# A Mamba-style block on one core: GpSimd's multiply of the state by C, split into single states

## The chip, the cores and the metric

The kernel runs on one core of a Trainium2 chip. Five engines work side by side and are tied together by semaphores only: TensorE (PE, with its weight loads as PEld), VectorE (DVE), ScalarE (ACT), GpSimd (POOL) and SyncE (SP), which issues the transfers. The metric is the device time of the whole program in microseconds (us); the kernel before takes 2199.79 us, the median of 3 runs from 2198.55 to 2200.21.

## The reference, cut to what matters

The program normalises x, runs a state-space layer over it and adds the result, and then does the same with a feed-forward layer. Almost all of the time goes with the scan of the first layer. For each of 2 sequences of 4096 tokens there are 512 channels, and each channel has 16 states:

```python
def step(h, inp):
    dA_, u_, C_ = inp
    h = dA_ * h + u_
    y = jnp.sum(h * C_[:, None, :], axis=-1)
    return (h, y)
```

`dA` is an exponential of a time step, `u` is built from B and the layer's input, and C has one value for each token and state. The sum over states (`y`) is then gated by another branch and projected out.

## The kernel before, in words

Channels lie on the 128 partitions and tokens along the free dimension. The 8192 tokens are cut into 16 chunks of 512 (`TC`). In a chunk there are 4 blocks of 128 channels (`KE`, index m) and in a block 16 states, which are handled as 8 pairs (`NP`, index i). So there are 16 x 4 x 8 = 512 steps, and step p is one pair of states of one block of one chunk. A pair has a slot of the buffer `ring`, which has 7 slots of 2 x 512 columns. One after another these things happen to a pair:

- ScalarE writes the decay `dA` of each state, an exponential of 512 columns (line 931), into one of three PSUM banks, `psum_da`. For 2 pairs of each 8 (`PE_PAIRS`) it goes into the ring instead.
- GpSimd makes `u` for both states in one multiply of 1024 columns (`make_u`, line 1628), into the ring. For the `PE_PAIRS` TensorE makes it in PSUM (line 601).
- VectorE scans each state over the 512 tokens (line 1254), from the last value of the chunk before, which `state` keeps. The result h goes to the ring.
- h is multiplied by C. For 8 of 32 pairs (`DVE_PAIRS`) VectorE does this itself, state by state (lines 1261 and 1262). For the other 24 GpSimd does it, both states in one multiply of 1024 columns, in place in the ring (`make_p`, line 1635). Before that VectorE has saved the last column of both states with one `tensor_reduce` of two columns (line 1266), which is also what tells GpSimd to start.
- TensorE turns the product and adds it up over the states in `psum_y`, with 4 transposes of 128 columns for each state (`add_up`, line 617). After the 8 pairs of a block VectorE gates the sum (line 1276).

Each engine takes its work in the order of its program. The loop over steps is written out by hand: at step s GpSimd does `make_u(s + 2)` and then `make_p(s)`. Everything else (projections, the feed-forward layer of the chunk before, the factors B and C of the next chunk with their turn by sine and cosine on GpSimd, lines 1642 to 1715) is slotted into the steps by the tables of numbers above `block_kernel`, which give the step at which each engine does it. B and C are brought to all partitions by transfers from HBM (`bcb`), with a semaphore `s_piece` for each state.

Counting semaphores tie this: `s_scan` counts scans, `s_state` the saved last columns, `s_p_pool` and `s_p_dve` finished products, `s_y` pairs that are added up. The lists `p_done` and `state_done` hold the count that each step has to wait for. A slot of the ring comes free by `s_y`. A bank of `psum_da` comes free by the scan, or by VectorE's own multiply where the scan wrote into the bank.

Of the kernel before, what the change touches and what calls it, by code (L numbers as in the profile page):

```python
# [8 lines left out]
ALU = mybir.AluOpType  # L9
ACT = mybir.ActivationFunctionType  # L10
AX = mybir.AxisListType.X

P = 128
TC = 512
# [7 lines left out]
DVE_PAIRS = ((4,), (1, 6), (3, 5, 6), (1, 6))  # L22
# [59 lines left out]
def block_kernel(nc, x, w_in, w_x, w_dt, b_dt, a_log, bc_bias, bc_norm, freqs, d_skip, w_out,  # L82
# [4 lines left out]
    KE = E // P  # L87
    NS = a_log.shape[2]
    NF = NS // 2
    NP = NS // 2  # L90
# [11 lines left out]
    RING = 7  # L102
# [12 lines left out]
    with ExitStack() as ctx:  # L115
# [72 lines left out]
        bcb = sb("bcb", [P, NS, 2, TC])  # L188
# [9 lines left out]
        ring = sb("ring", [P, RING, 2, TC])  # L198
        state = sb("state", [P, KE, NS])
# [27 lines left out]
        s_piece = [semaphore(f"s_piece{n}") for n in range(NS)]  # L227
# [102 lines left out]
        for p in range(NCH * STEPS):  # L330
            if p % NP in DVE_PAIRS[p // NP % KE]:
                n_dve += 2
                p_done.append((s_p_dve, n_dve))
            else:
                n_pool += 1
                p_done.append((s_p_pool, n_pool))

        def wait_dt(w, k):
# [4 lines left out]

        state_done, n_state = [], 0
        for p in range(NCH * STEPS):
            n_state += p % NP not in DVE_PAIRS[p // NP % KE]
            state_done.append((s_state, n_state))

        def u_by_pe(k, i):
# [13 lines left out]
        def on_dve(p):  # L363
            return p % NP in DVE_PAIRS[p // NP % KE]
# [105 lines left out]
        def tensor_program(e):  # L470
# [134 lines left out]
            def add_up(c, m, i):  # L605
                k = KE * c + m
                p = k * NP + i
                if i == 0:
                    wait_wq(w, k + 1)
                    w.wait_ge(s_gate, k)  # L610
                    for j in range(NJ):
                        e.matmul(psum_y[:, j * P:(j + 1) * P], qs_sb[:, m % 2, j * P:(j + 1) * P], ident[:, :],
                                 start=j == 0, stop=False, is_transpose=True, skip_group_check=True)
                w.wait_ge(*p_done[p])
                for a in range(2):
                    for j in range(NJ):
                        ins = e.matmul(psum_y[:, j * P:(j + 1) * P], ring[:, p % RING, a, j * P:(j + 1) * P],  # L617
                                       ident[:, :], start=False, stop=i == NP - 1, is_transpose=True,
                                       skip_group_check=True)
                ins.then_inc(s_y, 1)  # L620
# [585 lines left out]
        def vector_program(e):  # L1206
# [31 lines left out]
            def scan_pair(c, m, i):  # L1238
                p = (KE * c + m) * NP + i
                n0, rs, dve = 2 * i, p % RING, on_dve(p)  # L1240
                for a in range(2):
                    n = n0 + a
                    w.wait_ge(s_da, 2 * p + a + 1)
                    if i in PE_PAIRS:
                        w.wait_ge(s_u_pe, u_by_pe(KE * c + m, i))
                    else:
                        w.wait_ge(s_u, u_by_pool(KE * c + m, i))
                    if not first(c):
                        after_read(f"lq{m}", c)
                    in0, in1 = da_bank(p, a)[:, :], ring[:, rs, a, :]  # L1250
                    if i in PE_PAIRS:
                        in0, in1 = in1, in0
                    dst = da_bank(p, a)[:, :] if dve else ring[:, rs, a, :]
                    e.tensor_tensor_scan(dst, in0, in1, 0.0 if first(c) else state[:, m, n:n + 1], ALU.mult,  # L1254
                                         ALU.add).then_inc(s_scan, 1)
                    if dve:
                        w.wait_ge(s_scan, 2 * p + a + 1)
                        if a == 0:
                            w.wait_ge(s_piece[n0], 16 * (c + 1))
                            w.wait_ge(s_piece[n0 + 1], 16 * (c + 1))  # L1260
                        e.tensor_copy(state[:, m, n:n + 1], da_bank(p, a)[:, TC - 1:TC])
                        e.tensor_tensor(ring[:, rs, a, :], da_bank(p, a)[:, :], bcb[:, n, 1, :], ALU.mult).then_inc(  # L1262
                            s_p_dve, 1)
                if not dve:
                    w.wait_ge(s_scan, 2 * p + 2)
                    e.tensor_reduce(state[:, m, n0:n0 + 2], ring[:, rs, :, TC - 1:TC], AX, ALU.add).then_inc(s_state, 1)  # L1266

            def gate(c, m):
                k = KE * c + m
# [35 lines left out]
            def make_q(c, m):  # L1305
# [13 lines left out]
                else:  # L1319
# [1 line left out]
                    w.wait_ge(s_blast, c)  # L1321
                    w.wait_ge(s_blast_in, 32 * N_PE * c)
                    w.wait_ge(s_scan, 2 * (k - KE + 1) * NP)
                    w.wait_ge(s_state, sum(not on_dve(p) for p in range((k - KE + 1) * NP)))
                    w.wait_ge(s_p_dve, sum(2 * on_dve(p) for p in range((k - KE + 1) * NP)))
                    step(e.tensor_scalar(late[:, :], ps[:, 0:1], xp_last[:, (c - 1) % 2, m:m + 1], None, ALU.mult))
                    after_step()
# [278 lines left out]
        def gpsimd_program(e):  # L1606
# [22 lines left out]

            def make_p(p):  # L1630
                c, i = p // STEPS, p % NP
                w.wait_ge(*state_done[p])
                w.wait_ge(s_piece[2 * i], 16 * (c + 1))
                w.wait_ge(s_piece[2 * i + 1], 16 * (c + 1))
                e.tensor_tensor(ring[:, p % RING, :, :], ring[:, p % RING, :, :], bcb[:, 2 * i:2 * i + 2, 1, :],  # L1635
                                ALU.mult).then_inc(s_p_pool, 1)

            def norm_bc(c):
                wait_read(w, "ssm", c)
# [165 lines left out]
```

## Time and profile before

| | |
|---|---|
| median of 3 runs | 2199.79 us |
| the profiled execution | 2201.9 us |
| its span, first to last instruction | 2200.1 us |
| PE busy | 1979.2 us (90%) |
| PEld busy | 1639.7 us (75%) |
| DVE busy | 1869.2 us (85%) |
| ACT busy | 1744.5 us (79%) |
| POOL busy | 1918.3 us (87%) |
| mean granted TensorE clock | 0.979 |

Busy time is the time in which an engine has an instruction under way, and a matmul's end is modelled, so that 90% of PE is not 90% of its peak. The sum of the five is far above one span because the engines overlap. The chain that ended last gives POOL 32%, PE 23%, DVE 19%, ACT 17% and issue 7% of the span.

### The profile page before, as it was taken

The page shows a single profiled execution, that of the slowest core. Times are in us where ns is not written, and L with a number is a line of the kernel's source. Part 1 is how long each engine was busy: PE and PEld are TensorE (multiplying, and loading weights), DVE is VectorE, ACT ScalarE, POOL GpSimd, SP SyncE. Part 2 cuts the span into 40 slices and gives each one's busy share as a digit, 9 for nine tenths or more (in the row PEclk, how much of TensorE's full clock was granted, in tenths as well). Part 3 has the DMA queues.
Part 4 walks back from the last instruction along what each step waited for, and adds up shares of the span by engine and source line. Part 5 has one row for each costly group of instructions (what it writes and reads, how often), then busy time and mean ns, then how long its engine had stood idle before and what let it go on. Part 6 is the DMA issues. An engine that isn't in the chain of part 4 may idle for free.

```text
span 2200.1 us, 35148 instructions
## 1 busy us (share of the span) xinstructions
PE 1979.2 (90%) x12514; PEld 1639.7 (75%) x12514; DVE 1869.2 (85%) x3161; ACT 1744.5 (79%) x3449; POOL 1918.3 (87%) x1204
## 2 busy tenths in 40 slices
PE   4686999999999999999999999999999999999887
PEld 2556687777868778786877878677787877778776
DVE  4878899898988989898897989989898998989871
ACT  4475797878888787887879788787888878788666
POOL 0699999898998989899898989989898998989960
PEclk8798999999999999999999999999999999999999
DMA  2304022040402204040220403013040310404000
GB/s 84 145 1 155 1 81 85 1 165 1 145 20 70 96 1 164 1 145 20 68 97 1 164 1 144 21 29 137 1 145 20 115 51 10 155 1 145 20 1 20
DMA packets 76159, 150.03 MB, mean 68 GB/s; under 512 B 16209, under 2 KB 42321, under 8 KB 75729
## 3 DMA queue, kind: packets, MB, share of 16 engines
q1 hardware_dynamic: 75984, 147.81, 19.5%
q8 instruction: 98, 1.61, 0.3%
q14 instruction: 77, 0.62, 0.1%
HBM read 138.34 MB, written 9.44 MB: 67 GB/s over the span
## 4 chain that ended last, share of the span: by engine, by line
POOL 32%; PE 23%; DVE 19%; ACT 17%; issue 7%; SPq 0%; DMA 0%; POOLq 0%; DVEq 0%; ACTq 0%
POOL ring L1628 17%; POOL ring L1635 13%; DVE ring L1254 10%; PE psum_y L617 5%; PE psum_f L498 5%; DVE psum_da L1254 3%; PE psum_f L632 3%; PE psum_da L601 2%; ACT dt L1015 2%; ACT psum_da L931 2%; ACT ring L931 2%; PE psum_f L671 2%; DVE ring L1262 1%; PE psum_f L485 1%; PE psum_f L539 1%
## 5 line engine op out<-in xcount | busy, mean ns | idle before, releaser
L1635 POOL TENSOR_TENSOR ring<-ring,bcb 128x1024 f32<-128x1024 f32 x384 | 906.9, 2368 | 123.9 <-DVE state L1266 121.9
L1628 POOL TENSOR_TENSOR ring<-ws_sb,bcb 128x1024 f32<-128x1024 f32 x384 | 908.7, 2373 | 9.9 <-DMA bcb<-rows 9.9
L931 ACT ACTIVATE psum_da<-dt,a_sb 128x512 f32<-128x512 f32 x768 | 514.6, 685 | 195.0 <-DVE ring L1254 148.1
L1254 DVE TENSOR_TENSOR_SCAN ring<-psum_da,state,ring 128x512 f32<-128x512 f32 x476 | 584.0, 1268 | 61.7 <-ACT psum_da L931 56.6
L617 PE MATMUL psum_y<-ident,ring 128*128 128x128 f32 x4096 | 529.0, 275 | 62.0 <-POOL ring L1635 61.7
L617 PEld LDWEIGHTS psum_y<-ident,ring 128*128 128x128 f32 x4096 | 467.3, 142 | 148.5 <-POOL ring L1635 104.4
L1254 DVE TENSOR_TENSOR_SCAN ring<-ring,state,psum_da 128x512 f32<-128x512 f32 x196 | 239.9, 1266 | 25.7 <-ACT ring L931 20.0
L1254 DVE TENSOR_TENSOR_SCAN psum_da<-psum_da,state,ring 128x512 f32<-128x512 f32 x196 | 251.3, 1282 | 4.6 <-POOL ring L1628 4.6
L661 PE MATMUL psum_f<-h_t,w_sb 128*128 128x256 f32 x1000 | 232.0, 382 | 11.0 <-DVE oms L1294 6.0
L671 PE MATMUL psum_f<-w_sb,wide 128*128 128x257 f32 x960 | 220.0, 382 | 0.4 <-issue 0.4
L661 PEld LDWEIGHTS psum_f<-h_t,w_sb 128*128 128x128 f32 x1000 | 183.8, 190 | 47.5 <-issue 10.6
L671 PEld LDWEIGHTS psum_f<-w_sb,wide 128*128 128x128 f32 x960 | 178.1, 190 | 26.0 <-issue 2.8
L1262 DVE TENSOR_TENSOR ring<-psum_da,bcb 128x512 f32<-128x512 f32 x256 | 174.4, 681 | 0.0
L931 ACT ACTIVATE ring<-dt,a_sb 128x512 f32<-128x512 f32 x256 | 170.1, 715 | 0.4
L601 PE MATMUL psum_da<-bcb,yg 128*128 128x128 f32 x1024 | 136.2, 285 | 16.5 <-DVE ring L1262 15.6
L601 PE MATMUL psum_da<-bcb,h_t 128*128 128x128 f32 x1024 | 131.7, 284 | 19.6 <-DVE ring L1254 16.5
L601 PEld LDWEIGHTS psum_da<-bcb,h_t 128*128 128x128 f32 x1024 | 127.9, 200 | 22.4 <-issue 17.0
L601 PEld LDWEIGHTS psum_da<-bcb,yg 128*128 128x128 f32 x1024 | 126.5, 198 | 23.2 <-DVE ring L1262 19.9
L507 PE MATMUL psum_f<-w_in_sb,xn_t 128*128 128x512 f32 x256 | 123.4, 605 | 17.0 <-ACT zs L975 16.2
L1071 ACT ACTIVATE wide<-psum_f,b_sb 128x256 f32<-128x256 f32 x240 | 97.9, 466 | 34.4 <-PE psum_f L681 18.7
L498 PE MATMUL psum_f<-xn_t,w_in_sb 128*128 128x512 f32 x256 | 120.1, 605 | 0.8 <-ACT xn_t L983 0.8
L632 PE MATMUL psum_f<-w_out_sb,yg 128*128 128x256 f32 x512 | 118.4, 385 | 0.9 <-ACT yg L969 0.7
(232 smaller groups left out, 3077.2 us busy)
## 6 DMA issues: line engine op xcount, KB each, us to landing
bcb<-rows SPq DMA_DIRECT2D x192, 512.0 KB, 6.0
bcb<-rows SPq DMA_DIRECT2D x64, 256.0 KB, 3.7
x_in<-x SPq DMA_DIRECT2D x17, 512.0 KB, 5.3
x<-x SPq DMA_DIRECT2D x15, 512.0 KB, 3.9
out<-x SPq DMA_DIRECT2D x15, 512.0 KB, 2.9
w_sb<-w SPq DMA_DIRECT2D x2, 1024.0 KB, 8.5
w_in_sb<-w_in SPq DMA_DIRECT2D x1, 1024.0 KB, 5.4
rows<-rows_sb SPq DMA_DIRECT2D x16, 64.0 KB, 1.6
```

The lines of the kernel that those rows point to most:

```text
L498: ins = e.matmul(ps[:, :], w_in_sb[:, i, m * P:(m + 1) * P], xn_t[:, i, :], start=i == 0, stop=i == KD - 1)
L507: ins = e.matmul(ps[:, :], xn_t[:, i, j * P:(j + 1) * P], w_in_sb[:, i, E:2 * E], start=i == 0, stop=i == KD - 1)
L601: ins = e.matmul(da_bank(p, a)[:, j * P:(j + 1) * P], w_turned[m][:, j * P:(j + 1) * P], bcb[:, 2 * i + a, 0, j * P:(j + 1) * P], start=Tr ...
L617: ins = e.matmul(psum_y[:, j * P:(j + 1) * P], ring[:, p % RING, a, j * P:(j + 1) * P], ident[:, :], start=False, stop=i == NP - 1, is_tra ...
L632: ins = e.matmul(ps[:, j % 2 * DM:(j % 2 + 1) * DM], yg[:, m, j * P:(j + 1) * P], w_out_sb[:, m, :], start=m == 0, stop=m == KE - 1)
L661: ins = e.matmul(ps[:, a * HALF:(a + 1) * HALF], w1_sb[:, i, m * P:(m + 1) * P], h_t[:, i, half * HALF:(half + 1) * HALF], start=i == 0, s ...
L671: ins = e.matmul(banks[j][:, 0:DM + 1], hidden_of(c, half)[:, m, j * P:(j + 1) * P], w2_sb[:, m, :], start=m == 0, stop=m == KH - 1, skip_ ...
L931: e.activation(dst, dt_of(c, m), ACT.Exp, scale=a_sb[:, m, 2 * i + a:2 * i + a + 1]).then_inc(s_da, 1)
L1254: e.tensor_tensor_scan(dst, in0, in1, 0.0 if first(c) else state[:, m, n:n + 1], ALU.mult, ALU.add).then_inc(s_scan, 1)
L1262: e.tensor_tensor(ring[:, rs, a, :], da_bank(p, a)[:, :], bcb[:, n, 1, :], ALU.mult).then_inc(s_p_dve, 1)
L1628: e.tensor_tensor(ring[:, p % RING, :, :], wb, bcb[:, 2 * i:2 * i + 2, 0, :], ALU.mult).then_inc(s_u, 1)
L1635: e.tensor_tensor(ring[:, p % RING, :, :], ring[:, p % RING, :, :], bcb[:, 2 * i:2 * i + 2, 1, :], ALU.mult).then_inc(s_p_pool, 1)
```

## The change

GpSimd's `make_p` becomes two multiplies of 512 columns, one for each state, and each waits for its own count of `s_state` and its own piece of C. VectorE saves the last column of each state with a copy of its own, right behind that state's scan and behind a wait for that scan. TensorE waits before the 4 transposes of each state, where it waited once for the pair. The counts of `s_state` and `s_p_pool` go up by two for a pair.

```diff
@@ p_done
-                n_pool += 1
+                n_pool += 2
@@ state_done
-            n_state += p % NP not in DVE_PAIRS[p // NP % KE]
+            n_state += 2 * (p % NP not in DVE_PAIRS[p // NP % KE])
@@ add_up
-                w.wait_ge(*p_done[p])
                 for a in range(2):
+                    w.wait_ge(p_done[p][0], p_done[p][1] - 1 + a)
@@ scan_pair
-                if not dve:
-                    w.wait_ge(s_scan, 2 * p + 2)
-                    e.tensor_reduce(state[:, m, n0:n0 + 2], ring[:, rs, :, TC - 1:TC], AX, ALU.add).then_inc(s_state, 1)
+                    else:
+                        w.wait_ge(s_scan, 2 * p + a + 1)
+                        e.tensor_copy(state[:, m, n:n + 1], ring[:, rs, a, TC - 1:TC]).then_inc(s_state, 1)
@@ make_q
-                    w.wait_ge(s_state, sum(not on_dve(p) for p in range((k - KE + 1) * NP)))
+                    w.wait_ge(s_state, sum(2 * (not on_dve(p)) for p in range((k - KE + 1) * NP)))
@@ make_p
-                w.wait_ge(*state_done[p])
-                w.wait_ge(s_piece[2 * i], 16 * (c + 1))
-                w.wait_ge(s_piece[2 * i + 1], 16 * (c + 1))
-                e.tensor_tensor(ring[:, p % RING, :, :], ring[:, p % RING, :, :], bcb[:, 2 * i:2 * i + 2, 1, :],
-                                ALU.mult).then_inc(s_p_pool, 1)
+                for a in range(2):
+                    w.wait_ge(s_state, state_done[p][1] - 1 + a)
+                    w.wait_ge(s_piece[2 * i + a], 16 * (c + 1))
+                    e.tensor_tensor(ring[:, p % RING, a, :], ring[:, p % RING, a, :], bcb[:, 2 * i + a, 1, :],
+                                    ALU.mult).then_inc(s_p_pool, 1)
```

GpSimd's own order, at its first steps of the first chunk (- is before, + is now, the rest stands in both; line 1628 makes u, line 1635 multiplies by C):

```order
 L1628 TENSOR_TENSOR ring<-ws_sb,bcb 128x1024 [waits s_piece3,s_piece2]
 L1628 TENSOR_TENSOR ring<-ws_sb,bcb 128x1024 [waits s_piece5,s_piece4]
-L1635 TENSOR_TENSOR ring<-ring,bcb 128x1024 [waits s_state] x2
+L1635 TENSOR_TENSOR ring<-ring,bcb 128x512 [waits s_state] x4
 L1628 TENSOR_TENSOR ring<-ws_sb,bcb 128x1024 [waits s_piece9,s_piece8]
-L1635 TENSOR_TENSOR ring<-ring,bcb 128x1024 [waits s_state]
+L1635 TENSOR_TENSOR ring<-ring,bcb 128x512 [waits s_state] x2
```

Each multiply by C has become two of half the width, and both wait for VectorE. The multiplies for u stand where they stood, at their old width.

VectorE's order in the middle of a later chunk (line 1254 is the scan, 1266 the saving of the last column, 1303 other work of the step):

```order
 L1254 SCALAR_TENSOR_TENSOR ring<-psum_da,state,ring 128x512 [waits s_u,s_da]
-L1254 SCALAR_TENSOR_TENSOR ring<-psum_da,state,ring 128x512 [waits s_da]
-L1266 TENSOR_REDUCE state<-ring 128x2 [waits s_scan]
-L1254 SCALAR_TENSOR_TENSOR ring<-psum_da,state,ring 128x512 [waits s_u,s_da]
-L1254 SCALAR_TENSOR_TENSOR ring<-psum_da,state,ring 128x512 [waits s_da]
-L1266 TENSOR_REDUCE state<-ring 128x2 [waits s_scan]
+L1266 COPY state<-ring 128x1 [waits s_scan]
+L1254 SCALAR_TENSOR_TENSOR ring<-psum_da,state,ring 128x512 [waits s_da]
+L1266 COPY state<-ring 128x1 [waits s_scan]
+L1254 SCALAR_TENSOR_TENSOR ring<-psum_da,state,ring 128x512 [waits s_u,s_da]
+L1266 COPY state<-ring 128x1 [waits s_scan]
+L1254 SCALAR_TENSOR_TENSOR ring<-psum_da,state,ring 128x512 [waits s_da]
```

The second scan of a pair stood right behind the first. Now a copy that waits for the first scan stands between them.

TensorE's order at one pair, between two pieces of other work (lines 485 and 586):

```order
 L485 MATMUL psum_f<-ident,stage 128x128 x3
-L617 MATMUL psum_y<-ident,ring 128x128 [waits s_p_dve]
-L617 MATMUL psum_y<-ident,ring 128x128 x7
+L617 MATMUL psum_y<-ident,ring 128x128 x4
+L617 MATMUL psum_y<-ident,ring 128x128 [waits s_p_dve]
+L617 MATMUL psum_y<-ident,ring 128x128 x3
 L586 MATMUL psum_f<-lam_q,dt_t 128x128 [waits s_read0]
```

The eight transposes are the same and stand in the same place. The wait ahead of the first has become one ahead of the first and one ahead of the fifth.

## Rows read from the trace of the kernel before

**Rows 1.** Page, costliest groups: line, engine, out<-in, shapes, count | busy us, mean ns | idle before.
```profile
L1635 POOL TENSOR_TENSOR ring<-ring,bcb 128x1024 f32<-128x1024 f32 x384 | 906.9, 2368 | 123.9 <-DVE state L1266 121.9
L1628 POOL TENSOR_TENSOR ring<-ws_sb,bcb 128x1024 f32<-128x1024 f32 x384 | 908.7, 2373 | 9.9 <-DMA bcb<-rows 9.9
```

**Rows 2.** Busy time in three stretches of one chunk: stretch and length in us, then each engine.
```profile
1078.00:1130.00 52.00, 48.16 (x351) 43.34 (x350) 48.51 (x81) 43.02 (x94) 51.79 (x24) 1.00 0.46 157
1130.00:1147.00 17.00, 15.78 (x89) 11.57 (x86) 16.36 (x31) 11.86 (x23) 17.00 (x8) 1.00 0.17 54
1147.00:1207.00 60.00, 57.80 (x352) 46.24 (x351) 46.08 (x78) 54.38 (x102) 51.89 (x47) 1.00 0.01 1
```

**Rows 3.** Chain that ended last, shares by line from 1078 to 1130 us.
```profile
by line: POOL ring L1628 49.4%; POOL ring L1635 33.0%; issue 16.3%; DVE ring L1254 2.4%; POOL bc_sq L1715 0.5%; POOLq L79 0.3%; DVEq L79 0.0%
```

**Rows 4.** The same chain in order of time, 1127 to 1136 us: start, length, what.
```profile
1127.22 2.33 POOL ring L1628
...
1129.64 2.35 DVE ring L1254 x2
...
1132.72 2.32 DVE ring L1254 x2
...
1135.14 1.23 DVE ring L1254
```

**Rows 5.** The same chain, four of its pieces from 1152 to 1204 us.
```profile
1158.42 5.18 PE psum_f L498 x12
...
1171.13 2.35 DVE ring L1254 x2
...
1177.48 2.79 ACT dt L1015 x4
...
1203.63 0.31 POOL rope_a L1703
```

**Rows 6.** Line 1635 alone in the three stretches: POOL busy (count), clock, DMA.
```profile
1078.00:1130.00 52.00, 26.56 (x12) 1.00 0.46 157
1130.00:1147.00 17.00, 8.98 (x4) 1.00 0.17 54
1147.00:1207.00 60.00, 21.22 (x9) 1.00 0.01 1
```

**Rows 7.** Line 1266 alone in the three stretches: DVE busy (count), clock, DMA.
```profile
1078.00:1130.00 52.00, 1.71 (x11) 1.00 0.46 157
...
1147.00:1207.00 60.00, 1.40 (x10) 1.00 0.01 1
```

**Rows 8.** POOL in order of time: start, duration, line, operation, [idle before].
```profile
1065.04 2.36 POOL L1635 TENSOR_TENSOR ring<-ring,bcb 128x1024 f32<-128x1024 f32 x1
1067.36 2.36 POOL L1628 TENSOR_TENSOR ring<-ws_sb,bcb 128x1024 f32<-128x1024 f32 x1
...
1075.46 0.31 POOL L1703 TENSOR_TENSOR rope_a<-bc,sc 128x64 f32<-128x64 f32 x1 [0.80 <-ACT sc L1087]
1075.73 0.31 POOL L1704 TENSOR_TENSOR rope_b<-bc,sc 128x64 f32<-128x64 f32 x1
```

**Rows 9.** POOL groups of 128 columns: count | busy us, mean ns.
```profile
L1655 POOL TENSOR_TENSOR bc<-bc,bc_norm_sb 128x128 f32<-128x128 f32 x16 | 7.4, 461 | 1.3
...
L1645 POOL TENSOR_TENSOR bc_sq<-bc 128x128 f32<-128x128 f32 x16 | 6.4, 400 | 1.3
```

**Rows 10.** DVE in order of time, a pair that GpSimd multiplies: two scans, saved column, next work.
```profile
1086.46 2.45 DVE L1254 TENSOR_TENSOR_SCAN ring<-psum_da,state,ring 128x512 f32<-128x512 f32 x2
...
1088.94 0.15 DVE L1266 TENSOR_REDUCE state<-ring 128x2 f32<-128x2 f32 x1
1089.02 0.69 DVE L1276 TENSOR_TENSOR gated<-psum_y,zs 128x512 f32<-128x512 f32 x1
```

**Rows 11.** The scan's durations: count, min/median/max ns.
```profile
L1254 DVE TENSOR_TENSOR_SCAN ring<-psum_da,state,ring x476: 1249/1260/1285, 204.7 to 2126.3; 128x512 f32<-128x512 f32 x159
```

**Rows 12.** Who waited for whom over the whole span: us in total, times, longest.
```profile
POOL ring L1635 <- DVE state L1266: 121.9, 56, 4.7
PEld psum_y L617 <- POOL ring L1635: 104.4, 86, 4.0
```

**Rows 13.** VectorE's copy of one column at line 1310: min/median/max ns.
```profile
L1310 DVE COPY xp_last<-xs_sb x64: 143/145/155, 66.8 to 2079.7; 128x1 f32<-128x1 f32 x64
```

## The prediction, made before the changed kernel had run

> **What bounds the kernel now.** I read the page's costliest groups first. GpSimd has two kinds of large instruction, 384 of 2368 ns and 384 of 2373 ns [rows 1]: 1815.6 of its 1918.3 busy us. The change splits the first kind. It idles only 123.9 us before that kind and 9.9 us before the other, so it is close to being the bound over the whole span, and the next question is where in a chunk it really is.
>
> For that I took one chunk, 129 us from 1078 to 1207, and cut it where the chain of waits changes engine. From 1078 to 1130 GpSimd is busy 51.79 of 52 us [rows 2], and the chain is GpSimd nearly alone: 49.4% and 33.0% at its two lines, and GpSimd is busy through the 16.3% "issue" as well, as its 51.79 us show [rows 2, 3]. VectorE has 3.5 us idle here. I call this stage A. At 1129.6 the chain passes to VectorE and runs through its scans until about 1136, then through ScalarE and TensorE [rows 4]; until 1147 VectorE is busy 16.36 of 17 us [rows 2]: stage B. From 1147 to 1207 the chain is mostly TensorE and ScalarE (projections, step sizes, sines), with only short visits to a scan, and GpSimd meets it again at 1203.63, where it has waited for the sines [rows 5]. VectorE is busy 46.08 of 60 us and GpSimd 51.89 [rows 2]: stage C. The other chunks repeat this; there are 16.
>
> **GpSimd's half multiply.** No multiply of 512 columns stands in the trace, so I place it by its neighbours. What counts is the distance from start to start. At 1024 columns it is 1067.36 - 1065.04 = 2.32 us, though one lasts 2.36: they overlap by some 0.05. At 64 columns it is 1075.73 - 1075.46 = 0.27 us [rows 8]. The slope is (2.32 - 0.27) / 960 = 2.135 ns a column, so 512 columns cost 0.27 + 448 x 0.002135 = 1.23 us, and two of them 2.45: 0.13 us more than one of 1024. From the durations at 128 columns, 400 and 461 ns [rows 9], and 2368 at 1024, the same line gives 1243 and 1278 ns for 512, less 50 of overlap, so that the split costs 0.07 to 0.14 us. I take 0.12, near the upper of these, since line 1655 reads a broadcast operand and waits, as a row nearer to this one. The bounds are 0 (nothing excludes that a single run of 512 columns is walked a little faster than two) and 0.24 (if the two do not overlap at all: 2 x 1.28 - 2.32). Over 384 pairs that is 46 us of GpSimd's time, and 9% of it at most could hide in its idle time. On the path it is 12 pairs in stage A [rows 6]: 12 x 0.12 = 1.4 us a chunk. The 4 and 9 pairs of stages B and C run beside VectorE's scans, and beside TensorE and ScalarE.
>
> The Trainium skill ("GPSIMD Engine Reference", 3.1 Elementwise) gives 4497 ns for a two-input multiply or add of 2048 columns. Set beside this kernel's 2368 for 1024, that makes a dearer start of each instruction: as an estimate from that page, 512 columns would take 2368 - 1065 = 1303 ns, the split would cost 0.19 us, and the forecast below would be 13 us higher. The rows at 64 and 128 columns speak against it, and I go by them.
>
> **VectorE's copy and its wait.** Before, the two scans overlap in the pipeline: from the first scan's start at 1086.46 to the work behind the pair at 1089.02 there are 2.56 us, with the reduction starting 0.03 after the scans end and the next instruction 0.08 after the reduction starts [rows 10]. Now each half is a scan of 1.26 to 1.27 us [rows 11], 0.03 until the copy starts, and 0.08 until the next may start: 1.38, twice 2.76. That is 0.20 us more a pair. The copy itself costs the same as the reduction it replaces (145 ns at line 1310 [rows 13], 155 for the reduction: 1.71 us for 11 [rows 7]); what is lost is the overlap of the scans, which the wait for the first scan forbids. The bounds are 0.12 (if the next scan starts right when the copy does, 2 x 1.30 less 2.48) and 0.28 (if it waits for the whole copy, 145 instead of 80 ns, twice, and less for the one in place). Behind the new wait stand, on VectorE, the second scan and all that follows; ScalarE waits for that scan to get a bank back.
>
> In stage A the 11 pairs [rows 7] add 11 x 0.20 = 2.2 us to VectorE, which has 3.5 idle and is given another 1.4 by GpSimd's own lengthening: it is covered. Were that cover gone, A would cost 2.2 instead of 1.4. In stage B two whole pairs and the first scan of a third are on the chain [rows 4], in the neighbouring chunks up to four: 3 x 0.20 = 0.6. In stage C the chain visits the scans of a pair, once here [rows 5], and single scans: 0.3.
>
> **TensorE's wait, and what the split gives back.** The second half of a product is ready as late as the whole was; the first 4 of 8 transposes can run before. So TensorE is through with a pair half a microsecond sooner after GpSimd ends it. Nothing waits longer there: what is queued behind the second wait (the next fill of a bank, u made by TensorE) stood behind the whole wait before. It waits for GpSimd 86 times for 104.4 us as a weight load [rows 12], nearly all where GpSimd is the bound and TensorE's own lead is worth nothing. GpSimd waits for VectorE's saved column 56 times, 3.5 times a chunk [rows 12]; there it may start on the first state 1.2 us sooner, and is done about 0.9 sooner, since VectorE is 0.2 later. In the chunk that I followed those waits all lie in stage C, and the chain takes none of them: stage A starts from the sines. I take nothing for it, and give it a rival.
>
> **The sum.** 1.4 + 0.6 + 0.3 = 2.3 us a chunk, 15.5 chunks' worth (the last has no chunk behind it): 36 us. Against the profiled execution of 2201.9 us that makes 2238; it stands 2 us above the median of 2199.8, so the forecast for a median is **2236 us**, 1.6% slower. With the low ends (0.04 GpSimd, 0.12 VectorE) the chunk is 0.5 + 0.5 = 1.0 us, so 2215; with 0.20 for both 3.3 us, so 2251.
>
> **The rivals.**
> Rival 1, faster: the earlier first half decides. Each of the 56 waits of GpSimd before line 1635 ends work 0.9 us sooner: 56 x 0.9 = 50 us against the 36 spent, so 2200 - 14 = 2186. It needs more than 40 of the 56 on the path; that is its turning point. For it speaks that 121.9 us of idle stand just there [rows 1, 12]; against it that the chain enters GpSimd in this chunk from the sines, and that in stage C TensorE is busy 57.80 of 60 us [rows 2].
> Rival 2, VectorE becomes the bound everywhere: every pair pays, 384 x 0.20 = 77 us, so 2277. For it: 16.36 of 17 us in B, and small slack in A, spread over many short waits. Against it: 14 us idle in C.
> Rival 3, hidden anyway: the halves cost GpSimd nothing in sum (bound 0), VectorE's extra fits in its idle time and B shrinks by the sooner first half: 2200.
> Rival 4, lock: VectorE's copy from SBUF to SBUF cannot run beside a GpSimd instruction and waits for its end. GpSimd is busy 87% of the time with instructions of 1.2 or 2.4 us, so the mean wait is about 0.8 us, and 768 copies make 600 us: 2800. Against it: line 1310 is such a copy, of one column, and of 64 none took over 155 ns [rows 13]. The Trainium skill ("SBUF — State Buffer", Who interferes with whom) names the copy as an instruction that can take the ports shared with GpSimd, and the reduction as one that never does. By that rule this change would be the costly kind; the 64 copies speak against it at one column.
>
> **How the numbers follow.** This kernel's measurement can tell 0.2%, about 4.4 us, from no change. The forecast case, slower by 10 to 55 us, has 0.66; rival 2 has 0.10, rival 4 has 0.01, rival 3 has 0.08 and rival 1 has 0.15. Of the forecast case all is slower. So slower has 0.77, the same 0.08, faster 0.15. The range has to leave out at most 0.2: from 2200, which leaves out rival 1's part, to 2266, which leaves out the far end of rival 2.
>
> **What the profile will show.** Line 1635 with 768 instructions of 1.25 to 1.29 us, about 46 us more busy time in all; a mean above 1.30 would say that the page's figure holds. Line 1266 as 768 copies near 150 ns; ones of over 0.5 us would be rival 4. Scan starts of a pair 1.38 us apart instead of 1.19. GpSimd idle before line 1635 falls below 121.9 us though the span grows. The chain's stage A longer by some 1.4 us a chunk, and the period of a chunk 131.3 us instead of 129. The forecast is wrong if the chain, once stage A has more and shorter links, goes over to VectorE in A as well (then 2250 to 2277), or if the waits in stage C turn out to carry the start of the sines (then 2200 and less).

## The result: 65 us slower

The changed kernel takes 2265.15 us, the median of 3 runs (2264.55 to 2268.15), against 2199.79 before: a ratio of 1.0295, with an interval from 1.0272 to 1.0319. The forecast was 2236 with a range of 2200 to 2266. So the direction was right and the time lies at the upper end of the range. Of the 65 us I had accounted for 36.

The page of the changed kernel, its engines first (busy us, share, instructions) and the chain that ended last:

```profile
span 2262.8 us, 35948 instructions
...
PE 2012.9 (89%) x12514; PEld 1660.5 (73%) x12514; DVE 1930.6 (85%) x3545; ACT 1746.4 (77%) x3449; POOL 1971.8 (87%) x1588
...
DVE 38%; ACT 24%; PE 17%; POOL 13%; issue 7%; SPq 0%; DMA 0%; DVEq 0%; POOLq 0%; ACTq 0%
...
L1635 POOL TENSOR_TENSOR ring<-ring,bcb 128x512 f32<-128x512 f32 x768 | 965.4, 1285 | 119.3 <-DVE state L1266 114.1
...
L1266 DVE COPY state<-ring 128x1 f32<-128x1 f32 x768 | 118.2, 154 | 26.4
```

GpSimd has 53.5 us more to do and VectorE 61.4. The shares of busy time are the same as before, 87% and 85%. What has turned over is the chain: GpSimd had 32% of it and VectorE 19%, and now VectorE has 38% and GpSimd 13%. GpSimd's idle time before line 1635 has hardly shrunk, from 123.9 [rows 1] to 119.3 us, though it may start half a pair sooner.

The busy time in the three stages of one chunk (stretch and length, then PE, PEld, DVE, ACT and POOL busy with their counts):

```profile
1107.00:1160.00 53.00, 48.84 (x349) 43.22 (x348) 50.00 (x92) 43.45 (x95) 53.00 (x35) 1.00 0.45 153
1160.00:1178.00 18.00, 16.51 (x94) 12.35 (x93) 17.55 (x35) 12.07 (x23) 18.00 (x12) 1.00 0.17 55
1178.00:1238.00 60.00, 57.44 (x346) 45.42 (x346) 47.08 (x85) 53.74 (x101) 52.75 (x56) 1.00 0.01 1
```

Against [rows 2] stages A and B are each about 1 us longer. This is the chunk that the prediction followed, and it is an unusual one, at the change from the first sequence to the second. Before, its period was 128.0 us where the others nearly all had 129.1, and VectorE idled 3.5 of 52 us in its stage A. In an ordinary chunk of the kernel before, VectorE idles half as much there:

```profile
561.00:613.00 52.00, 47.56 (x342) 42.53 (x341) 50.26 (x86) 42.39 (x93) 51.79 (x26) 1.00 0.43 153
```

The chain through stage A of an ordinary chunk, by line, first in the kernel before (561 to 613 us) and then in the changed kernel (706 to 758 us), shows what the chunk that was followed does not show:

```profile
by line: POOL ring L1628 49.4%; POOL ring L1635 35.4%; issue 13.8%; DVE ring L1254 2.5%; POOL b_cols L1711 0.6%; POOL bc_sq L1715 0.5%; POOLq L79 0.3%; DVEq L79 0.0%
```

```profile
by line: DVE ring L1254 49.7%; DVE psum_da L1254 9.3%; issue 6.7%; PE psum_f L681 4.0%; DVE ring L1262 3.7%; DVE state L1266 3.6%; DVE ws_sb L1303 2.6%; DVE qs_sb L1315 2.5%; DVE psum_f L1347 2.5%; DVE lam_w L1290 2.0%; ACT wide L960 1.9%; 
```

Taken over the same 52 us of each of the 14 chunks, the chain through stage A was never VectorE's before: it was GpSimd's in eleven chunks and ran through several engines in three. In the changed kernel it is VectorE's in nine, GpSimd's in four and mixed in one. The chunk that was followed is one of the four, with 42.0% and 36.7% at GpSimd's two lines from 1107 to 1160 us.

A chunk's period is read from one GpSimd instruction that stands once in each, line 1664 (start, duration, line):

```profile
697.64 0.24 POOL L1664 TENSOR_TENSOR ang<-cum_sb,freq_sb 128x32 f32<-128x32 f32 x1 [0.58 <-DVE cum_sb L1438]
...
829.64 0.24 POOL L1664 TENSOR_TENSOR ang<-cum_sb,freq_sb 128x32 f32<-128x32 f32 x1 [0.60 <-DVE cum_sb L1438]
...
963.44 0.24 POOL L1664 TENSOR_TENSOR ang<-cum_sb,freq_sb 128x32 f32<-128x32 f32 x1 [0.61 <-DVE cum_sb L1438]
...
1098.37 0.24 POOL L1664 TENSOR_TENSOR ang<-cum_sb,freq_sb 128x32 f32<-128x32 f32 x1 [0.59 <-DVE cum_sb L1438]
```

The three periods are 132.00, 133.80 and 134.93 us. Before they were 129.1 us nearly throughout. Of the 14 periods of the changed kernel behind the first, which is short, one is 132.0, eleven lie between 133.5 and 134.9, and two, at the change from one sequence to the other and at the start, are 130.4 and 130.6. A cost that comes with each instruction would be the same in every chunk. So there are two things: a steady one of about 3 us and one that comes and goes, 1.5 to 3 us.

What comes and goes is TensorE's clock. In the chunk of 134.93 us, TensorE alone (stretch and length, busy, granted clock, DMA):

```profile
1016.00:1024.00 8.00, 5.45 (x30) 1.00 0.00 0
1024.00:1030.00 6.00, 5.16 (x24) 0.51 0.32 103
1030.00:1036.00 6.00, 6.00 (x30) 0.92 0.22 72
```

Its work there in order of time (start, duration, line, the idle time before it):

```profile
1022.66 0.66 PE L617 MATMUL psum_y<-ident,ring 128*128 128x128 f32 x4 [0.57 <-POOL ring L1635]
1024.85 2.09 PE L575 MATMUL psum_f<-lam_w,dt_t 128*128 128x128 f32 x8 [1.52 <-DVE x L1355]
1026.73 1.91 PE L617 MATMUL psum_y<-ident,ring 128*128 128x128 f32 x8
1028.43 3.15 PE L601 MATMUL psum_da<-bcb,h_t 128*128 128x128 f32 x16
```

TensorE was busy 5.45 of 8 us, in pieces between waits for GpSimd and one of 1.52 us for VectorE's line 1355. Then the granted clock is 0.51, which is its lower level of 1.2 GHz for almost the whole stretch. The 16 matmuls of line 601, which make u for a pair, take 3.15 us; at 1.00 they take 1.95. The scan of that pair waits for them (VectorE, same chunk):

```profile
1031.69 1.28 DVE L1254 TENSOR_TENSOR_SCAN ring<-ring,state,psum_da 128x512 f32<-128x512 f32 x1 [3.13 <-PE psum_da L601]
```

And the list of waits over the whole span (us, times, longest):

```profile
DVE ring L1254 <- PE psum_da L601: 26.3, 16, 3.1
```

In the kernel before that wait was 4.3 us in all, in 7 times. There the clock fell in this place in one chunk only, of 130.8 us; it fell once more at the border of the chunks of 131.1 and 131.5 us, 60 to 70 us away from this place. (One expectation below speaks of 12 of 15 chunks in the changed kernel; by the periods it is eleven of 14. Another gives the kernel before two such chunks; in this place it is one.)

What has grown ahead of this place is TensorE's wait for line 1355, as VectorE comes to it later. Over the whole span, before and then after (us, times, longest):

```profile
PE psum_f L575 <- DVE x L1355: 9.2, 13, 1.0
```

```profile
PE psum_f L575 <- DVE x L1355: 20.3, 13, 1.9
```

### The profile page after: what moved, and what is told of

It is laid out like the page before. It is cut to its first block, busy times and chain, and to the rows that moved or that the text cites. A ratio compares the mean times of both kernels' runs of the same rounds, so it can differ in the third digit from the quotient of the medians.

```text
span 2262.8 us, 35948 instructions
## 1 busy us (share of the span) xinstructions
PE 2012.9 (89%) x12514; PEld 1660.5 (73%) x12514; DVE 1930.6 (85%) x3545; ACT 1746.4 (77%) x3449; POOL 1971.8 (87%) x1588
## 4 chain that ended last, share of the span: by engine, by line
DVE 38%; ACT 24%; PE 17%; POOL 13%; issue 7%; SPq 0%; DMA 0%; DVEq 0%; POOLq 0%; ACTq 0%
DVE ring L1254 22%; POOL ring L1635 6%; POOL ring L1628 6%; DVE psum_da L1254 5%; PE psum_da L601 3%; PE psum_f L498 3%; ACT psum_da L931 3%; DVE ring L1262 2%; ACT ring L931 2%; PE psum_y L617 2%; ACT dt L1015 2%; DVE state L1266 2%; ACT junk L850 1%; ACT x_in L828 1%; PE psum_f L507 1%
## 5 line engine op out<-in xcount | busy, mean ns | idle before, releaser
L1635 POOL TENSOR_TENSOR ring<-ring,bcb 128x512 f32<-128x512 f32 x768 | 965.4, 1285 | 119.3 <-DVE state L1266 114.1
L1254 DVE TENSOR_TENSOR_SCAN ring<-psum_da,state,ring 128x512 f32<-128x512 f32 x476 | 607.3, 1276 | 51.7 <-ACT psum_da L931 49.9
L617 PE MATMUL psum_y<-ident,ring 128*128 128x128 f32 x4096 | 546.9, 278 | 47.6 <-POOL ring L1635 47.2
L617 PEld LDWEIGHTS psum_y<-ident,ring 128*128 128x128 f32 x4096 | 475.0, 144 | 142.3 <-POOL ring L1635 90.7
L1254 DVE TENSOR_TENSOR_SCAN ring<-ring,state,psum_da 128x512 f32<-128x512 f32 x196 | 249.4, 1273 | 41.7 <-PE psum_da L601 26.0
L601 PE MATMUL psum_da<-bcb,h_t 128*128 128x128 f32 x1024 | 137.6, 291 | 26.8 <-DVE ring L1254 19.4
L601 PEld LDWEIGHTS psum_da<-bcb,h_t 128*128 128x128 f32 x1024 | 133.8, 208 | 29.9 <-issue 19.3
L507 PE MATMUL psum_f<-w_in_sb,xn_t 128*128 128x512 f32 x256 | 122.5, 601 | 21.4 <-ACT zs L975 19.5
L1266 DVE COPY state<-ring 128x1 f32<-128x1 f32 x768 | 118.2, 154 | 26.4
```

Of the source, the lines that this page charges most:

```text
L507: ins = e.matmul(ps[:, :], xn_t[:, i, j * P:(j + 1) * P], w_in_sb[:, i, E:2 * E], start=i == 0, stop=i == KD - 1)
L601: ins = e.matmul(da_bank(p, a)[:, j * P:(j + 1) * P], w_turned[m][:, j * P:(j + 1) * P], bcb[:, 2 * i + a, 0, j * P:(j + 1) * P], start=Tr ...
L1266: e.tensor_copy(state[:, m, n:n + 1], ring[:, rs, a, TC - 1:TC]).then_inc(s_state, 1)
L1635: e.tensor_tensor(ring[:, p % RING, a, :], ring[:, p % RING, a, :], bcb[:, 2 * i + a, 1, :], ALU.mult).then_inc(s_p_pool, 1)
```

## The experiments

The first four ran on one chip, against its 2201.6 us before; the next four against 2200.8; the last three against 2201.7. All differences below are taken within their own group, where nothing else is said. The changed kernel itself ran in none of the three; its 65 us are those of the result. The edits are cut to the lines that matter; the kernels that split only some part have them behind a condition on the pair, and their lines stand some 6 to 20 further down than in the changed kernel.

**GpSimd's and TensorE's part alone.** VectorE as before; TensorE waits for each state as in the changed kernel.

```diff
-                e.tensor_tensor(ring[:, p % RING, :, :], ring[:, p % RING, :, :], bcb[:, 2 * i:2 * i + 2, 1, :],
-                                ALU.mult).then_inc(s_p_pool, 1)
+                for a in range(2):
+                    e.tensor_tensor(ring[:, p % RING, a, :], ring[:, p % RING, a, :], bcb[:, 2 * i + a, 1, :],
+                                    ALU.mult).then_inc(s_p_pool, 1)
```

> The GpSimd and TensorE part of the change alone: two multiplies of 512 columns and a TensorE wait for each state, while VectorE keeps its one reduction behind both scans. In the changed kernel GpSimd's two halves start 2.47 us before the next instruction, where one multiply took 2.32 to 2.33, so a pair costs GpSimd 0.14 us more. Theory A (VectorE has become the bound and its 0.21 us a pair is nearly the whole of the 65 us): GpSimd's part by itself shows only in stage A, 12 x 0.14 = 1.7 us a chunk, 15 to 30 us in all, 2215 to 2230. Theory B (GpSimd's more expensive halves are the main cost): 45 to 60 us, 2245 to 2260.

Measured 2218.3 us, 16.7 more (ratio 1.0071, 1.0054 to 1.0088). That is the low end of theory A. Its chunks take 130.4 us, 1.3 more than before, and the forecast's term for GpSimd was 1.4. The clock falls in none of them in the place named above. GpSimd's own time in the changed kernel is this (start, duration):

```profile
1111.96 2.38 POOL L1628 TENSOR_TENSOR ring<-ws_sb,bcb 128x1024 f32<-128x1024 f32 x1
1114.28 2.53 POOL L1635 TENSOR_TENSOR ring<-ring,bcb 128x512 f32<-128x512 f32 x2
1116.74 2.38 POOL L1628 TENSOR_TENSOR ring<-ws_sb,bcb 128x1024 f32<-128x1024 f32 x1
```

From the first half's start to the next instruction's there are 2.46 us, against 2.32 from the start of the line 1628 ahead of it: the split costs 0.14, where I had taken 0.12.

**VectorE's part alone.** GpSimd and TensorE as before.

```diff
-                if not dve:
-                    w.wait_ge(s_scan, 2 * p + 2)
-                    e.tensor_reduce(state[:, m, n0:n0 + 2], ring[:, rs, :, TC - 1:TC], AX, ALU.add).then_inc(s_state, 1)
+                    else:
+                        w.wait_ge(s_scan, 2 * p + a + 1)
+                        e.tensor_copy(state[:, m, n:n + 1], ring[:, rs, a, TC - 1:TC]).then_inc(s_state, 1)
```

> VectorE's part alone: a wait and a copy behind each scan, while GpSimd keeps one multiply of 1024 columns behind both copies and TensorE waits once. VectorE pays 0.21 us a pair, 24 pairs a chunk. Theory A: 24 x 0.21 x 16 = 80 us at most, most of it visible, 45 to 70 us, 2245 to 2270. Theory B: VectorE's addition is covered by its idle time in two of the three stages, 10 to 20 us, 2210 to 2220.

Measured 2256.7 us, 55 more (1.0247, 1.0232 to 1.0262): theory A. GpSimd's instructions are untouched here, and it idles 178.7 us for VectorE. This part alone brings the clock drops too: VectorE's scans wait 21.4 us for line 601's u, 15 times.

**Both copies behind both scans.** Everything else as in the changed kernel.

```diff
-                    else:
-                        w.wait_ge(s_scan, 2 * p + a + 1)
-                        e.tensor_copy(state[:, m, n:n + 1], ring[:, rs, a, TC - 1:TC]).then_inc(s_state, 1)
+                if not dve:
+                    for a in range(2):
+                        w.wait_ge(s_scan, 2 * p + a + 1)
+                        e.tensor_copy(state[:, m, n0 + a:n0 + a + 1], ring[:, rs, a, TC - 1:TC]).then_inc(s_state, 1)
```

> As the changed kernel, but VectorE runs both scans back to back and then the two copies, so that the overlap of the two scans is kept and the change costs VectorE one more small instruction, about 0.07 us a pair, 27 us over all. GpSimd starts as late as before the change. Theory A: the loss of the overlap is most of the 65 us, so this takes about 25 to 40 us over the kernel before, 2225 to 2240. Theory B (GpSimd's halves cost it): 2250 to 2265 as in the changed kernel.

Measured 2216.0 us, 14.4 more (1.0062, 1.0047 to 1.0077). It is below both expectations: the copies add nothing that can be seen to the 16.7 us of GpSimd's and TensorE's part, and that part is what is left. The chain through stage A is GpSimd's again (565 to 617 us; lines 1642 and 1650 are its multiplies for u and by C), and TensorE's wait for line 1355 (1369 here) is 4.5 us:

```profile
by line: POOL ring L1642 47.5%; POOL ring L1650 44.8%; issue 8.7%; POOLq L79 0.2%
```

The clock doesn't fall in the place named above in any chunk. VectorE in the changed kernel, and then in this one, where lines 1264, 1277 and 1369 are the scan, the copy and other work (start, duration):

```profile
1115.57 1.28 DVE L1254 TENSOR_TENSOR_SCAN ring<-psum_da,state,ring 128x512 f32<-128x512 f32 x1
1116.88 0.15 DVE L1266 COPY state<-ring 128x1 f32<-128x1 f32 x1
1116.95 1.27 DVE L1254 TENSOR_TENSOR_SCAN ring<-psum_da,state,ring 128x512 f32<-128x512 f32 x1
1118.26 0.15 DVE L1266 COPY state<-ring 128x1 f32<-128x1 f32 x1
1118.34 0.69 DVE L1276 TENSOR_TENSOR gated<-psum_y,zs 128x512 f32<-128x512 f32 x1
```

```profile
1098.34 2.45 DVE L1264 TENSOR_TENSOR_SCAN ring<-ring,state,psum_da 128x512 f32<-128x512 f32 x2
1100.71 0.27 DVE L1277 COPY state<-ring 128x1 f32<-128x1 f32 x2
1100.90 0.86 DVE L1369 SCALAR_TENSOR_TENSOR x<-psum_f,rstd_last,x 128x256 f32<-128x256 f32 x2
```

In the changed kernel a pair takes 1118.34 - 1115.57 = 2.77 us. With the copies behind it takes 1100.90 - 1098.34 = 2.56, as long as with the one reduction [rows 10]: the first copy starts 0.08 us before the recorded end of the two scans (1098.34 + 2.45), as the scan that it waits for is the one before the last. The 0.21 us come from a wait for the scan just issued, with the next scan behind that wait.

**TensorE waits once for a pair.** Else the changed kernel.

```diff
+                w.wait_ge(*p_done[p])
                 for a in range(2):
-                    w.wait_ge(p_done[p][0], p_done[p][1] - 1 + a)
```

> As the changed kernel, but TensorE waits once for a pair, as before. Both theories: TensorE's second wait costs nothing, and its earlier first half gives next to nothing, so 2262 to 2270. If the second wait itself were a cost, this one would be faster than 2260; if the earlier start was worth something, slower than 2272.

Measured 2253.0 us, 51.4 more (1.023, 1.0215 to 1.0246). So TensorE's second wait looked like a cost of 12 us (14 with each kernel against its own group), which both theories had ruled out. The wait of VectorE for line 601's u is 13.6 us here, against 26.3, and the clock falls in the place named above in five chunks, against eleven. That put me on the clock; whether the wait or the clock costs these 12 us was open until the last group.

**The split only in stages A and B, and only in stage C.** The function says for a pair whether GpSimd and VectorE split it; the second kernel has `not (...)` around the condition. TensorE waits once for each pair that is not split. For a split pair it waits for each state, as in the changed kernel: the two expectations say one wait throughout, and that is not what ran.

```diff
-            return not on_dve(p)
+            return not on_dve(p) and (p % 32 >= 23 or p % 32 <= 6)
```

> GpSimd's and VectorE's split only for the pairs of stages A and B (steps 23 to 31 and 0 to 6 of each 32, 13 pairs a chunk), the other pairs as before; TensorE waits once for a pair throughout. Theory C (VectorE is near its bound where GpSimd is, so its 0.21 us a pair counts in A and B only): 13 x 0.21 = 2.7 us a chunk, nearly all of the 52 us that the whole split costs with one TensorE wait, 2240 to 2253. Theory D (VectorE's addition counts everywhere, in C by the passages of the chain through its scans): 13/24 of it, 2225 to 2232.

> The complement: the split only for the 11 pairs of stage C (steps 7 to 22 of each 32), TensorE waits once. Theory C: covered by VectorE's idle time there, and GpSimd's earlier start may even give a little, 2195 to 2206. Theory D: 11/24 of the 52 us, 2218 to 2228.

Measured 2236.0 us, 35 more (1.0155, 1.014 to 1.017), for the first, and 2216.7, 16 more (1.0067, 1.005 to 1.0083), for the second. The two add up to 51. That the whole split with one wait of TensorE costs 51 too says nothing, since these two kernels have both waits; with both, the whole split costs 65. Both totals miss theory C (40 to 53 and nothing) and theory D (28 and 24). The periods are clearer, since the drops of the clock are in them too: with the split in A and B the chunks without a drop take 130.7 us and those with one 132.4, and with the split in C nearly all take 130.3. So the steady part is 1.6 us a chunk for 13 pairs and 1.2 for 11, nearly in proportion to their number as theory D has it, and together as much as the 2.9 of the changed kernel. The drops go with the pairs of A and B: they come in eight chunks there, and in one with the split in C. The second kernel's chain through stage A is GpSimd's in nearly every chunk, as before, with 49.3% and 35.4% at its two lines in an ordinary one. So its 1.2 us are lost elsewhere, and the chain through stage C shows where. Before and then in the changed kernel, in the chunk that was followed (shares of 60 us by line):

```profile
by line: PE psum_f L498 11.5%; PE psum_y L617 7.3%; PE psum_f L632 6.2%; DVE ring L1254 6.0%; ACT ring L931 5.5%; ACT psum_da L931 5.4%; ACT dt L1015 4.6%; POOL ring L1628 3.9%; PE psum_f L539 3.7%; issue 3.6%; ACT x_in L828 3.5%; ACT wide 
```

```profile
by line: DVE ring L1254 17.7%; PE psum_f L498 6.2%; DVE psum_da L1254 6.0%; issue 5.9%; ACT ring L931 5.5%; ACT dt L1015 4.6%; POOL ring L1628 3.9%; ACT x_in L828 3.5%; ACT wide L1080 3.3%; ACT psum_da L931 3.3%; ACT junk L850 3.2%; DVE rin
```

VectorE's scans into the ring have gone from 6.0% to 17.7% of the stage. In an ordinary chunk they have gone from 6.1% (630 to 690 us) to 18.6% (775 to 835 us), and to 18.6% as well with the split in C only. No run has VectorE's copies alone in stage C. That it is they, and not GpSimd's halves, rests on two others: VectorE's part alone (filled, see below) has the same 18.6% there, and the kernel with both copies behind both scans, which has the halves, 11.9%. So VectorE's 14 us of idle time in stage C, or 12 in an ordinary chunk, don't hide its pairs there. The idle time of VectorE there is lumped (in the chunk that was followed, nearly all of it lies in six pieces of 1.4 to 2.5 us, five of them waits for ScalarE), and between the lumps stand rows of pairs, each 0.21 us longer.

**Filling TensorE's idle time.** The changed kernel, with the four matmuls of line 586 for m = 2 issued three times in each chunk instead of once. They compute the same values into the same bank. The trace shows each as two instructions, so that 8 become 24, and TensorE has 1.8 us more to do.

```diff
-                for j in range(NJ):
+                for j in list(range(NJ)) * (3 if m == 2 else 1):
                     ins = e.matmul(ps[:, j * P:(j + 1) * P], dt_t[:, j, m * P:(m + 1) * P], lam_q[:, j, :],
                                    start=True, stop=True)
```

> The changed kernel with TensorE's matmuls of line 586 for m = 2 issued three times instead of once in each chunk (the same values into the same bank), 2 us of work more in a place where TensorE idles in small pieces for GpSimd and VectorE. In the changed kernel the granted clock drops to 0.50 right behind that place in 12 of 15 chunks, u of TensorE comes late, and such a chunk takes 133.5 to 134.9 us instead of 132.0. Theory E (the drop is the consequence of this idle time and costs 1.5 us a chunk): the drop goes, 2242 to 2250. Rival: the drop comes from elsewhere or the lateness of u has another cause, and the additional work changes nothing or costs up to 2 us a chunk, 2262 to 2295.

> The kernel before with the same repeated matmuls. Its clock drops in 2 of 15 chunks only, which take 131 us instead of 129.1. Theory E: the 2 or 3 drops go and the added work is hidden, 2194 to 2200. Rival: TensorE's 2 us are not hidden, 2200 to 2232.

The changed kernel filled takes 2241.3 us, 40.4 more than before (1.018, 1.0165 to 1.0195), and so 24 less than the changed kernel (25 with each against its own group), with more work in it; that is 1 us below the range of theory E. The kernel before, filled, takes 2200.0 (0.9995, 0.9986 to 1.0004): the repeated work is hidden, and there is nothing to win. TensorE in the filled changed kernel (stretch and length, busy, granted clock):

```profile
1010.00:1016.00 6.00, 5.40 (x36) 1.00 0.00 0
1016.00:1022.00 6.00, 4.97 (x43) 1.00 0.26 87
```

The same in order of time:

```profile
1011.75 2.84 PE L586 MATMUL psum_f<-lam_q,dt_t 128*128 128x128 f32 x24
...
1018.22 1.16 PE L575 MATMUL psum_f<-lam_w,dt_t 128*128 128x128 f32 x8 [1.03 <-DVE x L1355]
...
1020.09 1.95 PE L601 MATMUL psum_da<-bcb,h_t 128*128 128x128 f32 x16
```

And the scan of VectorE that uses that u:

```profile
1022.15 1.28 DVE L1254 TENSOR_TENSOR_SCAN ring<-ring,state,psum_da 128x512 f32<-128x512 f32 x1 [0.21 <-PE psum_da L601]
```

The wait for line 1355 is still there with 1.03 us, but the clock stays at 1.00, line 601 takes 1.95 us and VectorE waits 0.21 instead of 3.13. The periods are 132.0 to 132.4 us in all chunks but the two that are short in the changed kernel too, at 130.4 and 130.6.

**As many additional matmuls in another place**, for m = 0, where TensorE is busy anyway.

```diff
-                for j in list(range(NJ)) * (3 if m == 2 else 1):
+                for j in list(range(NJ)) * (3 if m == 0 else 1):
```

> A control for the filled kernels: the changed kernel with as many additional matmuls of line 586, but for m = 0, some 7 steps sooner in the chunk, where TensorE has other work. Theory E (what the filling did is to close the idle time right before the drop): the drops stay, 2262 to 2270, or more by up to 1 us a chunk. Rival (more work of TensorE anywhere keeps the clock up): 2238 to 2246.

Measured 2270.7 us (1.0313, 1.0297 to 1.0328): the clock falls in the same place in 12 chunks, and nothing is won. From its list of waits:

```profile
DVE ring L1254 <- PE psum_da L601: 31.4, 16, 3.5
```

So it is not more work anywhere that helps, but work shortly ahead of the drop.

**The filling with one wait of TensorE, and with VectorE's part alone.** The edits are those of above put together.

> The changed kernel with one TensorE wait for a pair (which by itself took 2253) and with line 586 for m = 2 issued three times. The changed kernel with that filling took 2241. Theory F (the second wait of TensorE costs nothing by itself; it only makes the clock drop more often and for longer): 2238 to 2244, equal to that. Rival (the wait itself costs TensorE time, 12 us): 2226 to 2232.

> VectorE's part alone (which took 2257, with clock drops in most chunks), with line 586 for m = 2 issued three times. Chunks of it without a drop took 131.7 us against 129.1 before, so without drops 2.6 us x 15.5 = 40: 2236 to 2244. GpSimd's part alone cost 17, the whole without drops 41, so the two parts don't add up: VectorE's covers most of GpSimd's. Rival: they do add up, then VectorE's alone is 24 us, 2222 to 2228.

With one wait and filled: 2246.7 us (1.0198, 1.0181 to 1.0215). The 12 us that the second wait seemed to cost are gone once the clock holds; the second wait is then even 4 us ahead if each is taken against its own group (1.0180 against 1.0198), though the intervals touch, so I call that equal or slightly better. The 2246.7 lie 3 us above theory F's range and 15 above the rival's. VectorE's part alone and filled: 2242.4 (1.0182, 1.0167 to 1.0197), as much as the whole change filled. The parts do not add up, and the chain of VectorE's part, filled, says why: in stage A of an ordinary chunk (571 to 623 us) it has the same 49.7% at VectorE's scans into the ring as the changed kernel. With its waits VectorE alone makes stage A about as long as GpSimd's halves would make it, and the two don't come one on top of the other.

## Why the prediction was right or wrong

The 65 us by the runs: GpSimd's halves and TensorE's wait alone 17; with VectorE's copies and no clock drops 40; with the drops 65. So the 36 us of the forecast stand against 40 without drops, and what is missing from it is mostly the clock. In the chunk that the prediction followed, where the clock held, its sum even holds: 2.3 us were forecast, and the period went from 128.0 to 130.4. The others went from 129.1 to 132.0 without a drop and to 133.5 to 134.9 with one. I wrote that the other chunks repeat this one, and they don't. The steps one by one:

- **GpSimd's half multiply: the price right, its place in the sum not.** 0.14 us a pair against 0.12 taken; by itself, 1.3 us a chunk against 1.4. But VectorE's part alone, filled, costs as much as both together, so in the changed kernel these 1.4 us are not an addend. The Trainium skill ("GPSIMD Engine Reference", 3.1 Elementwise) has its 4497 ns for an add of 2048 columns with two inputs, where I had written "multiply or add". The estimate that I had worked out from it, 0.19 us and 1303 ns, is too high; the 768 halves have a mean of 1285 ns, and the rows at 64 and 128 columns [rows 8, 9] led closer.
- **VectorE's wait: right for a pair, wrong for a chunk. This is one of the two steps that failed.** 2.77 us against 2.76 forecast for a pair. I then gave it 0.9 us a chunk, since I took it as covered in stage A and counted only the pairs that the chain *then* visited in B and C. The 3.5 us of cover in stage A were read off an unusual chunk; an ordinary one has 1.7, and 2.2 were added. In nine of 14 chunks the chain through stage A went over to VectorE, which is what I had named as a sign that the forecast is wrong, with 2250 to 2277 for it. But it cost little there: in the filled changed kernel the chunks whose chain through A is VectorE's and those where it is GpSimd's have the same periods of 132.0 to 132.4, so the two ways are about equally long. By the two kernels that split only some stages, A and B together cost 1.6 us a chunk, where I had 2.0, and C costs 1.2, where I had 0.3. Alone this part costs 40 us without drops, 2.7 a chunk by the periods of 131.8 against 129.1, and 1.6 a chunk on top of GpSimd's. In stage C, 14 us of idle time were no cover either: a run of VectorE's instructions between two waits for others gets longer by all of its pairs, and then the chain runs through it. It visits VectorE's scans there three times as much.
- **TensorE: nothing for its wait and nothing given back: right for the wait itself, and the clock left out. This is the step that cost the forecast most.** I had written that nothing waits longer there, u made by TensorE included. The wait itself costs nothing (filled: 2241 and 2247). But I never asked what a later VectorE does to TensorE's idle time. TensorE's waits for line 1355 went from 9.2 to 20.3 us, it is left with short pieces of work between waits, the granted clock falls to 1.2 GHz once in most chunks right behind them, and u of TensorE is late for VectorE. VectorE's part brings this about by itself; with both copies behind both scans the same waits are 4.5 us and no such drop comes. The drops are 24 of the 65 us, more than either term that I had and most of the 29 us that the forecast lacks. The TensorE page of the Trainium skill ("TensorE: Matmul & The Clock Gate", Part 1: The HAM clock gate) says that the clock is throttled by default and that activity releases it. Here the trace agrees in so far as the clock was 0.51 behind 8 us in which TensorE was busy for 5.45, and stayed at 1.00 in the filled kernel, where it was busy for 5.40 of 6 ahead of the same place.
- **The rivals.** Rival 2 (VectorE becomes the bound everywhere, 2277) comes nearest, in time and in kind. The chain did go over to VectorE, in nine of 14 chunks through stage A and in the ordinary chunks through stage C, but its full price of 24 x 0.21 = 5.0 us a chunk was not paid, only 2.9 for both parts together. Rival 1 (earlier first half) is refuted: GpSimd's idle time for VectorE stayed at 114 us in 50 waits against 121.9 in 56 [rows 12]. Rival 4 (lock) is refuted by 768 copies of 153 to 157 ns, and rival 3, 2200, by every run with the halves or the copies.
- **The signs I named.** 768 instructions with a median of 1.275 us (224 of them took over 1.29, up to 1.46), copies near 150 ns and starts of 1.38 us apart came as named. GpSimd's idle time for VectorE before line 1635 did fall below 121.9 us, to 114.1. The period came otherwise: 131.3 was forecast, 132.0 came without a drop and up to 134.9 with one.

That 2265 lies inside the range, by 1 us, is luck: the upper end of 2266 had been set by rival 2, which has no clock in it. That the forecast's 36 us come near the 40 without drops is partly luck too, as VectorE's term was too small by more than half and GpSimd's was added to it.

What stays open: why the clock falls in one chunk and holds in the next, with nearly the same work ahead of it, and why the changed kernel with one wait of TensorE has fewer and shorter drops than with two (13.6 us of waits for u against 26.3), beyond that TensorE's work then comes in pieces of eight transposes and not of four. And no version was found that beats the kernel before; the best with the split is the one with both copies behind both scans, 0.6% slower.

## What to carry to other kernels

A wait for the instruction just issued, put between two independent instructions of one engine, costs their overlap each time, 0.21 us a pair of scans here; put the small dependent instructions behind both, where their wait is already met. Don't take an engine's idle share of a stage as cover for more work on it: count the instructions in each unbroken run between two of its waits, as each run grows by itself. Read the stages in more than one chunk, and not only in one at a border. And when a change makes an engine that feeds TensorE later, look at TensorE's pieces of idle time and at what stands right behind them: here one fall of the clock in most chunks cost 1.5 to 3 us each time, 24 of the 65 us.

## What the runs showed of the hardware that I had not expected

- Two copies of one column behind two scans cost as little as one reduction of both columns: 2.56 us for the pair either way, since the first copy starts 0.08 us before the scans' recorded end.
- TensorE's granted clock fell at the same place in eleven of 14 chunks, and the ordinary chunk that kept it was hardly different: ahead of line 575 TensorE had idled 1.59 us in the chunk of 132.0 us, where the clock held, and 1.89 and 1.52 us in two in which it fell.
- 1.8 us of repeated matmuls a chunk, put into a gap of TensorE, made the whole kernel 24 us faster; the same matmuls in another place made it no faster.
